# Choosing experts for groups of batches, and a new order in the second layer's attention loop

### Which function is being tuned?

```python
x = x + tanh(g_xattn[0]) * L0_xattn(layernorm(x), ctx)    # 16 heads, triangular mask, w_out
x = x + tanh(g_ffn[0])   * L0_ffn(layernorm(x))
x = x + tanh(g_xattn[1]) * L1_xattn(layernorm(x), ctx, ctx, mask)   # 8 heads, mask loaded, no w_out
x = x + tanh(g_ffn[1])   * L1_ffn(layernorm(x))

# L0_ffn: 8 experts, 256 -> 1024 -> 256, only the best expert's result is kept
logits = x @ wr + br
top_p, top_i = top_k(softmax(logits), 2)
gate = top_p[:, 0] / (top_p[:, 0] + top_p[:, 1])
out = gate * (gelu(x @ w1[e] + b1[e]) @ w2[e] + b2[e])     # e = top_i[:, 0]
# L1_ffn: 8 experts, 256 -> 256 -> 256, e = argmax(softmax(x @ Wg + bg)), no gate
```

### Which lines change?

The best expert, the one-hot tile, the ranks, the gate and the slots are found for groups of 4, 4, 4, 2, 1 and 1 batches instead of batch by batch. Each batch still adds its logits to a tile of its group. A group's ranks are one matmul with the triangular matrix over all its tiles and one matmul with ones for each tile (9, 9, 9, 5, 3 and 3 matmuls, 38 a layer), where the kernel before makes 5 small matmuls for each batch (80 a layer). The one-hot tiles and gates are doubled, the router's matmul is 84 columns wide instead of 88. GpSimd scatters rows when their group has its slots: in the loops from the third batch behind a group's end on, up to two batches in one iteration (one in layer 1 up to iteration 11), and the rest after the loop, which is 6 batches where it was 3.

In layer 1 the mask is loaded ahead of v and scaled one batch earlier; ScalarE normalises the rows of batch b+2 at the place where it copied its transposed form, and evacuates the transposed probabilities ahead of the exponential; TensorE transposes x and projects q later in the iteration.

```diff
+GROUPS = [(0, 4), (4, 8), (8, 12), (12, 14), (14, 15), (15, 16)]
+GT = 4 * TPB
+GROUP_OF = {k: g for g, (lo, hi) in enumerate(GROUPS) for k in range(lo, hi)}
+ENDS = {hi - 1: g for g, (lo, hi) in enumerate(GROUPS)}
...
# SyncE, layer 1, for each b
                         if b > 0:
+                            load_mask(b)
                             load_v(1, b)
-                            load_mask(b)
...
# GpSimd
                 def scatter(k):
-                    pool.wait_ge(R["slot_done", L], k + 1)
+                    pool.wait_ge(R["slot_done", L], GROUP_OF[k] + 1)
...
+                def scatter_some(b):
+                    for _ in range(2 if L == 0 or b > 11 else 1):
+                        if todo and b >= GROUPS[GROUP_OF[todo[0]]][1] + 3:
+                            scatter(todo.pop(0))
...
# GpSimd, layer 1
                     build_v(0)
+                    scale_mask(1)
                     rstd_batch(2)
                     for b in range(NB):
-                        if b + 1 < NB:
-                            scale_mask(b + 1)
                         if b + 2 < NB:
+                            scale_mask(b + 2)
                             make_kbd(b + 2)
...
-                        if b > 2:
-                            scatter(b - 3)
+                        scatter_some(b)
...
                 rstd_rows(NB - 1)
-                for k in range(NB - 3, NB):
+                for k in todo:
                     scatter(k)
...
# ScalarE, layer 1, iteration b
                     if b < NB - 2:
-                        xT_evac(b + 2)
+                        x_apply(b + 2)
+                    pt_evac(b, 1)
                     if b < NB - 1:
                         exp_unit(b + 1, 0)
-                    pt_evac(b, 1)
                     if b < NB - 2:
+                        xT_evac(b + 2)
                         q_evac(b + 2)
...
-                    if b < NB - 3:
-                        x_apply(b + 3)
...
# TensorE, route(k)
-                    if since(k, 1):
-                        pe.wait_ge(R["onehot_done", L], k)
-                        flat = one_hot[:].rearrange("p a b -> p (a b)")
-                        for j in range(TPB):
-                            for q in range(j + 1):
-                                pe.matmul(ps[:, 6, RK0 + j * E:RK0 + (j + 1) * E], (upper if q == j else ones_b)[:],
-                                          flat[:, q * E:(q + 1) * E], start=(q == 0), stop=(q == j))
-                        for q in range(TPB):
-                            ins = pe.matmul(ps[:, 6, CT0:CT0 + E], ones_b[:], flat[:, q * E:(q + 1) * E],
-                                            start=(q == 0), stop=(q == TPB - 1))
+                    if k - 1 in ENDS:
+                        g = ENDS[k - 1]
+                        first, hot, _ = group(g)
+                        pe.wait_ge(R["onehot_done", L], g + 1)
+                        pe.matmul(ps[:, 6, RK0 + first * E:RK0 + (GT + 1) * E], upper[:], hot[:, first:GT + 1, :].rearrange("p t e -> p (t e)"),
+                                  start=True, stop=False)
+                        for q in range(first, GT):
+                            ins = pe.matmul(ps[:, 6, RK0 + (q + 1) * E:RK0 + (GT + 1) * E], ones_b[:],
+                                            hot[:, q:q + 1, :].broadcast_to([P, GT - q, E]), start=False, stop=(q == GT - 1))
...
# TensorE, layer 1, iteration b
                     weigh_v(b, 0)
-                    if b < NB - 2:
-                        turn_x(b + 2)
                     turn_p(b, 1)
                     if b < NB - 1:
                         scores(b + 1, 1)
                     if b < NB - 2:
-                        project_q(b + 2)
+                        turn_x(b + 2)
                     if b > 1:
                         route(b - 2)
+                    if b < NB - 2:
+                        project_q(b + 2)
                     weigh_v(b, 1)
...
# VectorE, choose(k): the logits are added at each k, the rest only at a group's end
+                    dve.wait_ge(R["lg_done", L], k + 1)
+                    if k in ENDS:
+                        find_top(ENDS[k])
+                    if k - 1 in ENDS:
+                        place(ENDS[k - 1])
```

More of the change, by code:

```diff
@@ L57 @@
 LG0 = 16 * 17
-LGW = 88
+LGW = 84
 RK0 = LG0 + TPB * LGW
-CT0 = RK0 + TPB * E
+GROUPS = [(0, 4), (4, 8), (8, 12), (12, 14), (14, 15), (15, 16)]
+GT = 4 * TPB
+GROUP_OF = {k: g for g, (lo, hi) in enumerate(GROUPS) for k in range(lo, hi)}
+ENDS = {hi - 1: g for g, (lo, hi) in enumerate(GROUPS)}
 ATT = {
@@ L150, in flamingo_kernel @@
         brb = sb("brb", [P, E])
-        gate_new = sb("gate_new", [P, TPB])
+        gates = sb("gates", [P, 2, GT])
         slot_i = sb("slot_i", [P, NT], I32)
@@ L163, in flamingo_kernel @@
         token_f, token_i = sb("token_f", [P, 1]), sb("token_i", [P, RING], I32)
-        SCRATCH = 7360
+        SCRATCH = 7536
         scratch = sb("scratch", [P, SCRATCH])
@@ L189, in flamingo_kernel @@
                    [P, TPB, 6], [P, TPB, 2], [P, TPB], [P, TPB], [P, TPB], [P, 2 * HG], [P, 16],
-                   [P, TPB, D], [P, TPB, 6], [P, TPB, 2], [P, TPB], [P, TPB], [P, TPB, E], [P, TPB, E], [P, TPB, E],
-                   [P, TPB], [P, TPB], [P, TPB], [P, TPB, Z], [P, NC, S])
+                   [P, TPB, D], [P, TPB, 6], [P, TPB, 2], [P, TPB], [P, TPB], [P, GT, E], [P, GT, E], [P, GT, E],
+                   [P, GT], [P, GT], [P, GT], [P, TPB, Z], [P, NC, S])
         p_sb, kbd = [p0, p1], [kbd_a, kbd_b]
@@ L213, in flamingo_kernel @@
         total, tiles, tend, ones8, delta = (r_flat[:, 40 * (E + 1) + q * E:40 * (E + 1) + (q + 1) * E] for q in range(5))
-        one_hot = sb("one_hot", [P, TPB, E], BF16)
+        one_hot = sb("one_hot", [P, 2, GT + 1, E], BF16)
         row_base = sb("row_base", [P, E])
@@ L265, in flamingo_kernel, with group @@
         tokens_done, v_padded = sem("tokens_done"), sem("v_padded")
+        def group(g):
+            first = GT - TPB * (GROUPS[g][1] - GROUPS[g][0])
+            return first, one_hot[:, g % 2], gates[:, g % 2, first:GT]
         def uses(r):
@@ L484, in _ @@
             pool.memset(wr[:], 0.0).then_inc(wr_zeroed, 1)
-            for t in (ident, expert_rows, maskneg):
+            for t in (ident, expert_rows, maskneg, one_hot):
                 pool.memset(t[:], 0.0)
@@ L560, in add_bias @@
                     pool.tensor_tensor(t, t, gated_bo[:], ALU.add).then_inc(A["bo_done", 0], 1)
+                def scatter_some(b):
+                    for _ in range(2 if L == 0 or b > 11 else 1):
+                        if todo and b >= GROUPS[GROUP_OF[todo[0]]][1] + 3:
+                            scatter(todo.pop(0))
+                todo = list(range(NB))
                 def scale_mask(b):
@@ L716, in exp_gap @@
                 def exp_gap(k):
-                    act.wait_ge(R["gap_done", 0], k + 1)
-                    act.activation(gate_new[:], gate_new[:], ACT.Exp).then_inc(R["gate_exp", 0], 1)
+                    if k in ENDS:
+                        gate = group(ENDS[k])[2]
+                        act.wait_ge(R["gap_done", 0], ENDS[k] + 1)
+                        act.activation(gate, gate, ACT.Exp).then_inc(R["gate_exp", 0], 1)
                 def attnT_evac(b, j):
@@ L772, in _ @@
                     exp_unit(0, 1)
-                    x_apply(2)
                 def batch0(b):
@@ L1348, in _ @@
                 ch = Chain(dve, R["route_chain", L])
-                route_links = 7 if L == 0 else 5
+                ch.begin(0)
                 def row_stats(k):
@@ L1366, in over_e, with over_t @@
                 def over_e(ap):
-                    return ap.unsqueeze(2).broadcast_to([P, TPB, E])
-                def over_t(ap):
-                    return ap.unsqueeze(1).broadcast_to([P, TPB, E])
+                    return ap.unsqueeze(2).broadcast_to([P, ap.shape[1], E])
+                def over_t(ap, n):
+                    return ap.unsqueeze(1).broadcast_to([P, n, E])
                 def bank6(at, n):
@@ L1375, in choose @@
                 def choose(k):
-                    new, old = before(k, NB), since(k, 1)
-                    ch.begin(route_links * k)
                     dve.wait_ge(R["lg_ps", L], k + 1)
[L1381 to L1384, removed]
-                        ch.link(ins)
[L1386 to L1414, removed]
@@ L1415, in choose @@
-                    dve.tensor_tensor(one_hot[:], is_top, over_e(tmax2), ALU.is_equal).then_inc(R["onehot_done", L], 1)
-                    if L == 0:
[L1417 to L1420, removed]
+                    if k < NB:
+                        lo, hi = GROUPS[GROUP_OF[k]]
+                        at = GT - TPB * (hi - k)
+                        ins = dve.tensor_tensor(lg[:, at:at + TPB, :], bank6(LG0, TPB * LGW).rearrange("p (t e) -> p t e", e=LGW)[:, :, 0:E],
+                                                over_t(brb[:], TPB), ALU.add)
@@ new lines, in choose @@
```

(43 more changed lines are left out.)

### Where does the old version spend its time?

The page is one execution under the profiler, slowest core; times in us unless marked ns, Lnnn a source line. Parts: engine busy times, 40 slices in busy tenths (PEclk is TensorE's granted clock), DMA queues, the critical chain, the costliest instruction groups (busy, mean ns, idle before and its releaser), DMA issues.

```text
span 1039.6 us, 21110 instructions
## 1 busy us (share of the span) xinstructions
PE 895.3 (86%) x6104; PEld 772.8 (74%) x6105; DVE 529.9 (51%) x1536; ACT 493.3 (47%) x1224; POOL 358.1 (34%) x608
## 2 busy tenths in 40 slices
PE   3799999999998299999999999787877778649995
PEld 2677787787776299999999999676766677537773
DVE  1667877877876412222222221247877777633331
ACT  1355555555554144444444444344545444326663
POOL 5233544444443301111111111314565555513432
PEclk9999999999999599999999999998988888759998
DMA  4432432432311341111011110232222222033330
GB/s 113 131 109 64 101 109 73 113 99 73 85 38 54 116 119 32 37 31 40 28 41 33 33 34 6 56 74 60 71 66 74 70 59 54 32 102 100 108 94 30
DMA packets 120471, 71.84 MB, mean 69 GB/s; under 512 B 76749, under 2 KB 114246, under 8 KB 120399
## 3 DMA queue, kind: packets, MB, share of 16 engines
q1 hardware_dynamic: 111519, 52.05, 19.7%
q0 software_dynamic: 6816, 16.92, 4.6%
q10 hardware_dynamic: 2064, 2.00, 0.6%
HBM read 48.39 MB, written 24.38 MB: 70 GB/s over the span
## 4 chain that ended last, share of the span: by engine, by line
PE 64%; DVE 12%; issue 10%; POOL 6%; ACT 3%; DMA 2%; SPq 1%; ACTq 1%; POOLq 0%; DVEq 0%
PE ps L1210 17%; PE ps L1221 16%; PE ps L1015 6%; PE ps L984 4%; PE ps L928 3%; DVE scratch L1317 3%; PE ps L1044 3%; DVE scratch L1313 2%; PE ps L997 2%; POOL slot_rows L553 2%; PE ps L1069 2%; PE ps L940 2%; PE ps L1196 2%; PE ps L943 1%; DVE scratch L1274 1%
## 5 line engine op out<-in xcount | busy, mean ns | idle before, releaser
L1210 PEld LDWEIGHTS ps<-scratch 128*128 128x128 f32 x1560 | 186.3, 194 | 18.7 <-issue 10.6
L1210 PE MATMUL ps<-scratch 128*128 128x128 f32 x1560 | 192.0, 279 | 6.0 <-ACT scratch L860 5.9
L1221 PE MATMUL ps<-w2sb,scratch 128*128 x780 | 184.5, 384 | 0.5 <-ACT scratch L868 0.5
L868 ACT ACTIVATE scratch<-ps,b1T 128x128 f32<-128x128 f32 x390 | 109.0, 378 | 115.5 <-PE ps L1221 114.2
L1221 PEld LDWEIGHTS ps<-w2sb,scratch 128*128 128x128 f32 x780 | 142.1, 190 | 21.8 <-issue 1.5
L652 POOL DMA_INDIRECT x_between_layers<-scratch,token_i x39 | 38.4, 984 | 264.8 <-DVE scratch L1554 258.1
L1546 DVE TENSOR_SCALAR scratch<-scratch 128x256 f32<-128x256 f32 x78 | 32.9, 422 | 168.0 <-PE ps L1196 157.0
L848 ACT ACTIVATE scratch<-w1sb 128x256 f32 (+1 forms) x117 | 69.5, 625 | 88.3 <-PE ps L1210 69.5
L690 ACT ACTIVATE scratch<-scratch 128x616 f32<-128x616 f32 x96 | 68.7, 715 | 56.2 <-DVE scratch L1318 54.1
L1023 PE MATMUL ps<-w2sb,scratch 128*128 128x132 f32 x384 | 62.2, 322 | 31.2 <-ACT scratch L698 30.6
L1015 PE MATMUL ps<-w2sb,scratch 128*128 128x136 f32 x640 | 85.7, 281 | 1.9 <-ACT scratch L698 1.9
(11 more groups left out here) (166 smaller groups left out, 1427.2 us busy)
## 6 DMA issues: line engine op xcount, KB each, us to landing
scratch<-slot_rows SPq DMA_DIRECT2D x78, 130.0 KB, 2.1
w1sb<-in_L_ffn_w_dram SPq DMA_DIRECT2D x16, 512.0 KB, 4.0
w2sb<-in_L_ffn_w_dram SPq DMA_DIRECT2D x13, 512.0 KB, 5.1
xres<-in_x_dram SPq DMA_DIRECT2D x16, 256.0 KB, 5.3
xres<-x_between_layers SPq DMA_DIRECT2D x16, 256.0 KB, 2.8
w1sb<-in_L_ffn_W_dram SPq DMA_DIRECT2D x16, 128.0 KB, 2.6
w2sb<-in_L_ffn_W_dram SPq DMA_DIRECT2D x16, 128.0 KB, 2.8
w2sb<-in_L_ffn_w_dram SPq DMA_DIRECT2D x1, 1536.0 KB, 8.1
```

The source lines that it names most:

```text
L868: ins = act.activation(f_hT[:, n, :], ps[:, 2 * r + n // 4, (n % 4) * P:(n % 4 + 1) * P], ACT.Gelu, bias=b1T[:, n, bass.ds(e, 1)])
L1210: ins = pe.matmul(ps[:, 2 * r + n // 4, (n % 4) * P:(n % 4 + 1) * P], w1_tile[:, k, n * P:(n + 1) * P], f_xT[:, k, :], start=(k == 0), sto ...
L1221: ins = pe.matmul(ps[:, 6, 0:D], f_hT[:, k, :], flat(w2sb[:, bass.ds(e * KC + k, 1), :]), start=False, stop=(k == KC - 1))
```

### How fast was the old version?

| | before |
|---|---|
| median of 3 runs | 1040.68 us |
| the profiled execution | 1041.39 us |
| its span in the trace | 1039.6 us |
| PE busy | 895.3 us (86%) |
| DVE busy | 529.9 us (51%) |
| ACT busy | 493.3 us (47%) |
| POOL busy | 358.1 us (34%) |
| granted TensorE clock, mean | 0.944 of full |

### Did it help?

Change in run time: -3.5%.

The changed kernel took 1004.67 us (median of 4 runs, 1003.2 to 1007.36) beside 1040.98 us for the kernel before: a ratio of 0.9649, 95% interval 0.9616 to 0.9682, 36 us less.

A forecast was written before the change was run, and what follows sets the result against it. Layer 0's attention was taken as bound by TensorE, layer 1's by a ring of waits and no engine. Savings of 4 to 5 + 28 us, ends 0, gave 1008 us; with some lost again, 1011 us likeliest, range 996 to 1027 us.

The forecast's parts named there:

- What bounds layer 1, and what ends last there: Layer 1's attention: no engine bounds it, TensorE busy 48.14 of 60 us, VectorE 44.90; waits between engines end last.
- a ring of waits: Layer 1: VectorE waits 13 times, about 3 us each, for late masks; exponential, evacuation and TensorE (23.2 us) wait behind.
- The gain there: Layer 1's loop: some 11.6 us a batch instead of 13.6, 2 us less in 14 batches, 28 us.
- come back behind other steps: Layer 1: part of the mask's wait reappears elsewhere, so a batch takes some 11.6 us, above the engine floors.
- The floor by TensorE: Layer 1: TensorE's work allows no batch under 13.6 x 48.14/60 = 10.9 us at a clock of 0.89.
- The change breaks the ring in two places: Layer 1: masks come a batch earlier, and the evacuation of transposed probabilities goes ahead of the exponential; together 28 us.
- VectorE's saving by the groups: Layer 1: the grouped choice takes about 1 us a batch off VectorE's floor of 10.2 us.
- Layer 0's 4 to 5 us: Layer 0's attention, bound by TensorE: 80 rank matmuls become 38, 42 x 0.11 us saved, 4 to 5 us.
- VectorE's dropped operations are hidden in layer 0: Layer 0's attention: only TensorE's work counts, so the VectorE operations that go are mostly hidden; no size given.
- The ends in sum 0: Between the stages: VectorE's somewhat longer chain and six batches of scatters instead of three, taken as 0 in sum.
- The strongest case against: GpSimd's extra scatters and later x transposition: layer 1 gains nothing, both ends lose 5 us, 1047 us; chance of slower 0.03.

### Why was the prediction right, and where it was off?

**What bounds layer 1, and what ends last there: right.** The prediction named a ring of waits, a mask that GpSimd scales too late with ScalarE's evacuation behind it, as the place of the gain. The main cause of the measured outcome is that ring: with nothing but the mask loaded ahead of v and scaled a batch earlier the kernel took 1015.61 us beside 1040.43 us, 25 of the 36 us. VectorE's wait of 2.98 us, in eleven batches, disappeared, and the spacing of the batches fell from 13.9 to 10.9 us. What closes the ring, two scatters that wait for the newest slots and stand ahead of the mask on GpSimd, the prediction touched only in the words that these scatters would no longer wait. The name of the change, choosing for groups, is not where most of its gain lies: the groups alone took 1030.23 us, and that because for half of the loop no scatter stood ahead of the mask.

**The gain there: mis-sized.** The term was 11.6 us a batch, 2 us less than 13.6 in each of 14 batches, 28 us. The loop lost 41.0 us. The 13.6 us themselves were misread: the 190.3 us behind them hold fourteen batches and one tile more. Counted from first tile to first tile it was 13.3 us a batch before, 13.9 us in the steady part, and 10.3 us after. The prediction let part of the mask's wait "come back behind other steps". It did not come back: VectorE reached 93% busy. The step was right in kind and too cautious by a third.

**The floor by TensorE, 10.9 us "at that clock": undercut.** That the clock might rise was said and not sized. It rose from 0.89 to 1.00, and TensorE, busy 77.85 us in seven batches before (11.1 us each), was busy 94.62 us in ten after (9.5 us each). By an estimate from these rows, the 10.2 us a batch of the changed kernel could not have been reached with 11.1 us of TensorE's work, so some 0.9 us a batch may hang on the clock. It rose with the waits gone, and no run has the one without the other, so the two stay unparted.

**"The change breaks the ring in two places": partly wrong.** The mask and the order of ScalarE and TensorE were taken as two cuts of one ring. The order alone cost 21 us (1061.35 us). By the waits of that kernel this is because it puts the projection of q behind the router, which waits for what the late mask delays. Beside an early mask it gave 6.8 us without the groups (1015.6 to 1008.8 us), at the start of the loop, and 10.7 us with them (1015.4 to 1004.7 us). It cuts a second ring, through the normalised rows of a later batch: with mask and groups in the old order ScalarE normalises those rows as soon as GpSimd has their scale, and the evacuation, TensorE's product and VectorE's normalisation stand behind it, 10.9 us a batch with VectorE at 87% instead of 93%. Which of its moves does what was not tried apart; the place of the normalisation is what the chain of waits names.

**VectorE's saving by the groups, about 1 us a batch: near.** Ten batches hold 101.46 us of its work without groups and 94.09 us with them, 0.7 us each. Beside the early mask it pays only in the new order, 1008.8 to 1004.7 us; in the old order it is 1015.6 and 1015.4 us.

**Layer 0's 4 to 5 us: mis-sized, and given back.** TensorE does set the pace there, but four kernels without groups have a loop of 286.0 to 286.9 us and four with them 284.7 to 284.8 us, 1.7 us less. The sum took 42 rank matmuls fewer at 0.11 us each, a price from their busy time, and that price is the term that failed. The matmuls follow each other much faster. Here are the first of five and what follows them in the kernel before, and the first of nine and what follows in the changed one:

```profile
94.77 0.17 PE L1076 MATMUL ps<-one_hot,upper 128*128 128x8 bf16 x1
...
94.90 0.75 PE L997 MATMUL ps<-ident,scratch 128*128 128x128 f32 x5
```

```profile
155.38 0.20 PE L1088 MATMUL ps<-one_hot,upper 128*128 128x72 bf16 x1
...
155.62 0.74 PE L1010 MATMUL ps<-ident,scratch 128*128 128x128 f32 x5
```

Five take 0.13 us from start to start and nine 0.24 us, some 0.03 us each. The chain of waits gives the same: an iteration took 19.22 us with five of them (94.08 to 113.30 us) and 19.07 us without (75.01 to 94.08), and in the changed kernel 19.33 us with nine (154.69 to 174.02) and 19.06 us without. At 0.03 us, 42 fewer matmuls are 1.3 us. That VectorE's dropped operations are hidden in layer 0 was right, as the iterations without rank matmuls are equally long.

**The ends in sum 0: wrong.** Layer 0's end grew by 2.4 us and layer 1's by 2.9 us in the traces; over all eight kernels those with groups are 1.8 and some 2.5 us longer in the mean. The prediction saw both causes, VectorE's longer chain and six batches of scatters instead of three, and set them against nothing that got shorter. With four batches left in layer 0 instead of six its end was 25.0 us instead of 25.9, beside 23.5 us before, so the scatters left over are 0.9 us of it. The rest is put down to VectorE, which the chain of waits then follows, though no run took its steps away: at the last batches it does maximum, one-hot and gap first and then the slots, one waiting for the other, where the old code did the two side by side.

The strongest case against, GpSimd held up by more scatters, came true only at the ends. In the loop GpSimd is busy 48.14 of 60 us, where it was 35.23, and no mask waits for it any more. A trace of the predicted harm is there: from 785.71 to 795.42 us the chain of waits goes through two scatters and the row statistics behind them, and VectorE then waited 0.72 us for TensorE.

### What carries over to other kernels?

Where no engine is full, write down the ring: follow one wait back until it comes to the same instruction of the batch before, and ask which of its links could be done a batch earlier. Cheap work (here 0.6 us for a mask) that stands in an engine's fixed order behind work waiting for the newest result can hold up everyone who needs it, here by 3 us a batch; move the cheap work ahead before making the rest smaller. And try such moves together as well as alone: a new order that costs 21 us beside a late mask gains 7 to 11 us beside an early one, and the grouped choice gives 10 us beside a late mask, nothing beside an early one in the old order, and 4 us in the new.

### What did the runs show of the hardware?

- The granted clock of TensorE followed the stage's waits. It was 0.89 from 762.89 to 860.27 us of the kernel before, where TensorE was busy 77.85 of 97.38 us, 0.82 from 777.92 to 890.53 us of the new order alone (85.89 of 112.61 us), and 1.00 in the changed kernel from 735.57 to 837.11 us (94.62 of 101.54 us).
- An indirect scatter of 128 rows holds GpSimd for 0.96 us, with 0.30 us between two, and landed in layer 0 after 2.4 us at the least, 3.0 in the median and 6.9 at the most. The page "Perfetto Trace Analysis" of the Trainium skill, section "DMA Instruction — SWDGE (GPSIMD)", says that such an instruction ends in the profile when its descriptors are written, and not when the data has moved. The 0.96 us beside a landing after 2.4 us or more agree.
- A small VectorE operation four times as wide took little longer: in layer 0 a maximum over 16 columns 159 to 170 ns, over 64 columns 219 to 221 ns. The one that writes the one-hot tile as bf16 took 175 ns for 16 columns and 224 ns for 64; in layer 1's loop one of its three runs over 64 columns took 682 ns, the others 220 to 230, and why is open.
- The rank matmuls of 8 columns have 166 to 168 ns each, those of 64 and 72 columns 193 and 196 ns, so width is nearly free there too. They overlap: with 0.03 us from one start to the next, five held TensorE's order for 0.13 us and nine for 0.24 us.
